# Issuing a residual-input load from the GpSimd queue instead of the SyncE queue in an eight-core transformer layer

**Profiler page.** One profiled execution on the slowest core, in us unless ns is written; L12 is line 12 of the kernel. 1 busy time (PEld: TensorE's weight loads), 2 busy tenths in 40 slices (PEclk: granted clock), 3 DMA queues, 4 the chain that ended last, 5 costly groups with the idle time before them and its releaser, 6 DMA issues.

```text
span 2879.4 us, 37306 instructions; the slowest of 8 cores (2845.1 to 2879.4 us)
## 1 busy us (share of the span) xinstructions
PE 2723.5 (95%) x13296; PEld 1225.8 (43%) x13296; DVE 944.6 (33%) x1561; ACT 626.6 (22%) x1004; POOL 223.7 (8%) x469
## 2 busy tenths in 40 slices
PE   2969998999999899999999999999999999999999
PEld 1424443444444444344444444444444444444443
DVE  6335221233434422133344623123334362222212
ACT  4422210122123221022214232002212413101100
POOL 3001110121000110011000010001100001000000
PEclk9989999999999999999999999999999999999999
DMA  6856755576541664633543173453455136362235
GB/s 172 121 81 118 157 114 160 165 170 182 182 116 48 147 157 138 223 126 132 187 158 91 54 157 129 145 189 130 158 179 132 47 100 160 109 210 104 79 134 174
DMA packets 128793, 398.58 MB, mean 138 GB/s; under 512 B 15451, under 2 KB 15580, under 8 KB 127782
## 3 DMA queue, kind: packets, MB, share of 16 engines
q1 hardware_dynamic: 78350, 250.79, 26.1%
q0 software_dynamic: 23760, 90.85, 18.4%
q10 hardware_dynamic: 26504, 54.55, 5.1%
HBM read 415.40 MB, written 60.83 MB: 165 GB/s over the span
## 4 chain that ended last, share of the span: by engine, by line
PE 83%; DMA 11%; DVE 3%; issue 2%; ACT 1%; POOL 1%; SPq 0%; DVEq 0%; ACTq 0%; POOLq 0%
PE bank L749 41%; PE bank L766 20%; PE bank L704 7%; DMA xf<-wp 5%; DMA wd_t<-wd_s 4%; PE bank L673 4%; PE bank L782 4%; DMA xr_s<-hreg 2%; PE bank L808 1%; PE bank L770 1%; PE bank L784 1%; PE bank L660 1%; PE bank L851 1%; PE bank L824 1%; PE bank L843 0%
## 5 line engine op out<-in xcount | busy, mean ns | idle before, releaser
L749 PE MATMUL bank<-xnT,gu_t 128*128 128x512 bf16 x6144 | 1351.8, 380 | 0.0
L749 PEld LDWEIGHTS bank<-xnT,gu_t 128*128 128x128 bf16 x6144 | 597.4, 98 | 715.8 <-issue 13.0
L766 PE MATMUL bank<-wd_t,hreg 128*128 128x512 bf16 x3072 | 697.9, 382 | 24.7 <-DMA wd_t<-wd_s 24.4
L1061 DVE TENSOR_TENSOR hreg<-silu_t,bank 128x512 bf16<-128x512 bf16 x384 | 260.7, 685 | 960.5 <-PE bank L749 686.6
L766 PEld LDWEIGHTS bank<-wd_t,hreg 128*128 128x128 bf16 x3072 | 290.5, 98 | 385.0 <-issue 63.6
L1185 ACT ACTIVATE silu_t<-bank 128x512 bf16<-128x512 f32 x384 | 223.1, 593 | 1057.5 <-PE bank L749 1045.2
L1069 DVE TENSOR_TENSOR stg<-stg,bank 128x512 f32<-128x512 f32 x128 | 82.2, 684 | 522.6 <-PE bank L784 522.6
L704 PE MATMUL bank<-wqet,hreg 128*128 128x512 bf16 x1024 | 228.9, 381 | 0.8 <-issue 0.7
L704 PEld LDWEIGHTS bank<-wqet,hreg 128*128 128x128 bf16 x1024 | 99.0, 98 | 116.9 <-issue 5.6
L1117 ACT ACTIVATE xf<-stg,sm 128x1024 bf16<-128x1024 f32 x64 | 79.3, 1240 | 280.6 <-POOL sm L577 280.5
L673 PE MATMUL bank<-gu_t,xf 128*128 128x512 bf16 x512 | 116.5, 383 | 6.3 <-DVE sm L915 6.1
(11 more groups left out here) (145 smaller groups left out, 1194.7 us busy)
## 6 DMA issues: line engine op xcount, KB each, us to landing
wd_t<-wd_s SPq DMA_DIRECT2D x192, 512.0 KB
gu_t<-gu_s SPq DMA_DIRECT2D x132, 512.0 KB, 4.4
stg<-x SPq DMA_DIRECT2D x64, 512.0 KB, 3.9
stg<-x SPq DMA_DIRECT2D x128, 256.0 KB, 6.7
out<-stg ACTq DMA_DIRECT2D x128, 256.0 KB, 5.0
gu_t<-gu POOLq DMA_DIRECT2D x60, 512.0 KB, 6.7
xf<-wp POOLq DMA_DIRECT2D x32, 768.0 KB
gu_s<-gu_t ACTq DMA_DIRECT2D x24, 512.0 KB, 5.5
```

Of the source, the lines that this page charges most:

```text
L749: m = e.matmul(bank[w][:, :], gus[place][:, i, c, :], xnT[:, c, half * 1024 + tq * 512:half * 1024 + tq * 512 + 512], start=(c == 0), stop ...
L766: m = e.matmul(bank[w][:, :], hT[:, 4 * j + h, t * 128:(t + 1) * 128], wds[place][:, h, :], start=(j == 0 and h == 0), stop=(j == 5 and h ...
L1061: e.tensor_mul(hT[:, hc, tq * 512:(tq + 1) * 512], silu[tq % 2], bank[bk(s, 1)][:, :]).then_inc(V.sem, V.tick(s))
```

**Old kernel.**

| what | value |
|---|---|
| time, median of 3 (lowest, highest) | 2872.36 us (2871.13, 2881.59) |
| the profiled execution: its time, span of its slowest core (core 2) | 2880.96 us, 2879.4 us |
| spans of cores 0 to 7 | 2859.7, 2874.5, 2879.4, 2864.2, 2845.1, 2857.7, 2863.3, 2845.9 us |
| TensorE idle until a wd_t load, cores 0 to 7 | 18.6, 24.1, 24.4, 14.3, 14.6, 12.0, 15.1, 12.1 us |
| TensorE matmuls busy | 2723.5 us (95% of the span) |
| VectorE, ScalarE, GpSimd busy | 944.6, 626.6, 223.7 us |
| SyncE's queue (q1), GpSimd's (q0), ScalarE's (q10) | 250.79, 90.85, 54.55 MB |
| x loads of the down stage | 128 of 256 KB, median 6.7 us to landing |

**Reference program.**

```python
x = query                                   # [32, 2048, 1024] float32
xn = layernorm(x)
x + attn(xn) + ffn(xn)

# attn: q, k, v = xn @ W + b, 16 heads; rfft over the sequence; the 64 frequencies of
#       most energy in q are kept, softmax(q_re * k_re) weighs v_re, the rest of the
#       spectrum is the mean of q; irfft; @ Wo + bo
# ffn:
g  = xn @ (w_gate / 127).T                  # int32 weights, hidden size 3072
u  = xn @ (w_up / 127).T
h  = silu(g) * u
h @ (w_down / 127).T                        # the "down" stage
```

**Patch.** The four x loads of each part move from the SyncE block to the GpSimd block, at the same place in the list of steps (down, j = 2). Their waits, their buffers and their semaphores stay as they are. `emptied` in the GpSimd block is the same helper as in SyncE's.

```diff
 @block.sync
                 e.dma_start(out=wdsf[place], in_=wd_s[dh, j]).then_inc(C["wd%d" % place].sem, C["wd%d" % place].tick(s))
-                if j == 2:
-                    ev = ("even", b, half, g, dh)
-                    for i in range(4):
-                        place, by = SLOT[ev][i]
-                        if (half, g) == (0, 0):
-                            e.wait_ge(A.sem, A.at(("attout", b)))
-                            e.wait_ge(T.sem, T.at(("attout", b)))
-                        emptied(by)
-                        t = tile_of(half, g, i)
-                        e.dma_start(out=xst[place], in_=x_in[b, t * 128:(t + 1) * 128, dh * 512:dh * 512 + 512]).then_inc(
-                            C["xs%d" % place].sem, C["xs%d" % place].tick((ev, i)))
 @block.gpsimd
                     e.dma_start(out=wo, in_=wo_in).then_inc(C["wo"].sem, C["wo"].tick("wo"))
+            elif k == "down" and s[5] == 2:
+                b, half, g, dh, j = s[1:]
+                ev = ("even", b, half, g, dh)
+                for i in range(4):
+                    place, by = SLOT[ev][i]
+                    if (half, g) == (0, 0):
+                        e.wait_ge(A.sem, A.at(("attout", b)))
+                        e.wait_ge(T.sem, T.at(("attout", b)))
+                    emptied(by)
+                    t = tile_of(half, g, i)
+                    e.dma_start(out=xst[place], in_=x_in[b, t * 128:(t + 1) * 128, dh * 512:dh * 512 + 512]).then_inc(
+                        C["xs%d" % place].sem, C["xs%d" % place].tick((ev, i)))
             elif k == "down" and s[2:5] == (1, 1, 1) and s[5] >= 3 and s[1] + 1 < NB:
```

**Estimate beforehand.** TensorE bounds the down stages; core 2 could win 24.4 us of waits and about 8 us of slow clock, two thirds of 32 counted, 21 us. With cores 3 and 6 nearly as slow, 2872 - 20 = 2852 us, range 2838 to 2873.

**Outcome.** Faster: a run takes 0.51% less time than it did.

The changed kernel took 2867.48 us against 2881.25 us (medians over 16 runs of each). The ratio is 0.9949, with a 95% interval from 0.9927 to 0.9971: faster by 0.5%. The profiled executions' slowest cores had spans of 2855.5 us (core 5) and 2879.4 us before. Some executions of either kernel ran with the cores of a die at a lower clock; they are left out of the ratio, but not out of the medians.

What follows compares the result with a forecast made beforehand.

Steps and rivals of the forecast that it cites:

- the own queue: Down stages: the change takes the 1 MB of x out of the weights' queue, where a weight tile came 8.6 us after issue.
- the earlier issue: Down stages: each x load goes out once the store of two parts earlier has landed, about 20 us sooner, apart from stores.
- What bounds the down stage: Down stages: TensorE bounds them and, where it stops, waits for weights, 24.4 us in 16 waits on core 2.
- Why the weights were late: Step 3 of a part: four x loads, 1 MB, ahead in the same queue; the tile came 8.6 us after its issue.
- When x goes out: Down stages: x goes out about 20 us sooner, and for second halves already during the gate and up stage.
- The size: Core 2: 24.4 us of waits and about 8 us of slow clock; about two thirds of 32 us, 21 us, won.
- What GpSimd has to do there: GpSimd in the down stages: nothing else to issue, so x loads go out as soon as the earlier store has landed.
- The way to the other side: Down stages: x on its own queue takes DMA share, 32 parts lose about 0.5 us each, 2887 us; slower by over 0.5%: 0.10.
- The slow clock of the first stage: First down stage, core 2: granted clock fell to 0.94; about 8 us to win, 110.81 busy against 103.00.

**Why the prediction was right, and where its reasons were wrong.**

The main cause of the gain of 0.5% (2881.25 to 2867.48 us) is that x is loaded about 20 us sooner. A down stage has four parts, each of which multiplies six weight tiles, steps 0 to 5; in the kernel before, the x loads went out early in a part, into the burst in which the stores of the part before and the weight tiles of steps 2 and 3 were already under way. TensorE's waits for down weights fell from a mean of 16.9 us a core to 6.4 us. That x changed its queue had no part in it that the runs can show: with x on GpSimd's queue but held to the old time, the kernel took 1.0027 times the kernel before (0.9994 to 1.0060) and had waits of 13.2 to 48.3 us a core; with x left in SyncE's queue and issued about 15 us sooner, it took 0.9884 times (0.9827 to 0.9941) and the waits were 0.7 us on one core, 0.2 us on another and nothing on six. The prediction named both effects, the own queue and the earlier issue, and put the waits to the queue. That the change brought the earlier issue along with it is why the forecast came out; as far as it rested on the queue, that is luck.

- **What bounds the down stage.** The prediction had TensorE bound, with waits for weights as the only thing to win. Right: in the second sequence's first down stage TensorE was busy for 108.00 of 108 us on the slowest core of the changed kernel, and for 104.19 on that of the kernel before.
- **Why the weights were late.** The prediction put it to the 1 MB of x ahead of the weight tile in one queue. This step failed. In the 12 us that lead up to such a wait's end, the DMA engines of the kernel before were 0.90 busy at 314 GB/s, after 12 us at 0.29. With x on its own queue at the old time the same stretches read 1.00 and 0.24. A queue of its own gained nothing where the engines behind the queues were full. The Trainium skill, "DMA: Bandwidth & Descriptors", "Issuing engines are not separate DMA queues", says that DMAs initiated by the scalar, sync or gpsimd engine run on the same 16 engines and interleave; by the 1.0027 at the old time, the runs agree. The prediction named the stores under way only in passing, and they matter as much as x: the kernel before with each store cut to one row of its 128, and x as it was, took 0.9892 times (0.9841 to 0.9944) and had waits of 0 to 1.7 us a core. Either the stores or the x loads can be taken out of the burst; each alone cures it.
- **When x goes out.** About 20 us sooner was right (in the second sequence x for the third part went out at 1139.87 us, and that part began at about 1162 us). That the second half of a sequence would have its x during the gate and up stage was wrong for three of the four sequences: GpSimd first has the last layer norm of the next sequence in its program, and the eight loads went out at 685.42 us, about when the down stage began. This cost little, since few waits followed.
- **The size.** The prediction counted on two thirds of 32 us (24.4 us of waits and 8 us of slow clock on the slowest core), and 62% of the waits went. That the two agree is luck: it held a third back because x still shares the DMA engines, and with each x load cut to 2 KB 3.9 us of waits a core were left of the 6.4 to 7.8 us that the changed kernel had in two executions. In time it forecast 20 us of 2872, a factor of 0.9930; measured were 0.9949 (0.9927 to 0.9971) here and 0.9926 (0.9895 to 0.9957) when the changed kernel was timed a second time, and both intervals hold the forecast. The forecast of 2852 us is 15 us under the median of 2867.48, and most of that is not the change: the kernel before had 2872.36 in three runs and 2881.25 in sixteen, and the waits had been read from an execution of 2880.96 us but were taken off 2872. Core 2 itself fell from 2879.4 to 2837.5 us, yet the time is that of the slowest core, and cores 1, 3 and 5 stood at 2855 us.
- **What GpSimd has to do there.** The prediction said that GpSimd has nothing else to issue there. This step failed too, and it made most of the waits that were left; that it cost time beyond the noise is not shown. In the first sequence three converting loads follow the first eight x loads in GpSimd's program. The x loads wait for the attention's output until 407.13 us on core 5 and hold them back, so that they go out in a row at 411.63 us; in the kernel before, on core 2, they went out at 383.60, 389.75 and 397.33. The weight tile of step 3 came late by 2.6 to 6.6 us on every core, which is 34.1 of the 50.9 us of waits that were left over all cores. With the converting loads moved ahead of the x loads, that wait was gone on each of the four cores that had the full clock there, and the time was 0.9900 times that of the kernel before (0.9870 to 0.9931), an interval that overlaps those of the changed kernel.
- **The way to the other side.** The prediction feared the eight x loads at once at the start of a first half, for 0.5 us in each of 32 parts (16 us on 2872 make 2888 us; it wrote 2887). They did go out at once, and did no harm by themselves: with the converting loads ahead of them TensorE was busy for 16.00 of the 16 us that follow. With them behind, and each x load cut to 2 KB, the wait was still 1.9 to 5.6 us.
- **The slow clock of the first stage.** The prediction hoped to win back what the clock lost there. It did in part: the granted clock of the first down stage was 0.94 on two cores and 0.96 on a third before, behind the longest waits (4.3 and 5.2 us on the slowest core), and 0.97 to 1.00 on all after. But the four cores of the second die went from 1.00 down to 0.99, 0.97, 0.97 and 0.99, behind the new wait of the first part. With x in SyncE's queue and sooner, where no wait stood there, all eight had 1.00. What the clock gave back in time was not measured by itself.

What stays open: why the kernel with x on GpSimd's queue at the old time waited even longer (29.1 us a core in the mean) than the kernel before (16.9). Of the 12.2 us, 8.5 lie in the first sequence, where the converting loads were held back too, but 3.6 lie in the later ones. The ratios of the better variants, 0.9884 to 0.9900, overlap in their intervals with each other and with those of the changed kernel, so their order is not shown by the times; the waits tell them apart, in one execution each.

**What to carry to other kernels.**

A load that is late behind another load does not call for a second queue: look at the busy share of the DMA engines in the stretch that ends with the wait, and in the one before it. If one is full and the other nearly idle, move a transfer in time, which the same queue can do as well, or take out whatever else bursts there. And before instructions with long waits are put on an engine that runs its program in order, look at what stands behind them there: what they hold back comes out later, all at once.

**What the runs showed of the hardware.**

The DMA engines moved 308 to 314 GB/s of plain loads and stores on one core in two stretches of 12 us where they were 0.90 to 1.00 busy, with all eight cores at work. Where three converting loads were among them, 16 us at 0.90 busy moved 218 GB/s. The Trainium skill, "HBM Reference", "Specifications (TRN2)", has about 358 GB/s as the effective share of a core; these bursts stay under it.

Converting loads (int32 or float32 to bf16) take more of the DMA engines than their bytes suggest, counted as the profile counts them, by the bf16 that is written. In the kernel before, GpSimd's queue, which holds mostly converting loads and some gathers, took 18.4% of the engines for 90.85 MB, 0.20% for each MB, and SyncE's took 26.1% for 250.79 MB, 0.10% for each. The plain x loads brought 3.6 points for 33.57 MB with them to GpSimd's queue, 0.11% for each MB: so it is not the queue; whether it is the converting itself, the wider reads or the gathers was not tried. With each x load of the changed kernel cut to 2 KB, three such loads in a row went out at 410.85 us on core 4, and a weight tile of 512 KB issued at 411.81 us was under way for 12.4 us, with the engines 0.65 busy and 117 GB/s moved:

```profile
408.00:424.00 16.00, 10.51 (x48) 4.61 (x47) 0.69 (x1) 0.00 (x0) 4.12 (x9) 0.91 0.65 117
```
